# Softmax denominator divided out after the message matmul, in a graph attention layer on one core

### Which function is being tuned?

```python
h = relu(layernorm(x))
Qv, Ku = h @ W_Q.T, h @ W_K.T
score = einsum('md,md->m', Qv[dst], Ku[src]) / sqrt(128) * exp(-edge_weight)
keep = rank of score within its dst < 16
w = where(keep, exp(score - seg_max[dst]), 0)
denom = segment_sum(w, dst)
alpha = w / denom[dst]
agg = segment_sum(alpha[:, None] * (h[src] @ W_msg.T), dst)
out = x + relu(h @ W_self.T + agg)
```

### What was edited?

The 1/denominator leaves the three values per node that are spread to the edges (now two: minus the maximum, and the threshold). The reciprocal moves behind the edge weights on DVE. The message matmul `output` writes to its own PSUM area, and DVE multiplies its result by 1/denominator per node (`mix`). The W_self product is made at the head of `aggregate`, and ACT copies it from PSUM to SBUF (`Os`) just before it copies `Us`. One DVE product per edge tile set (`gr`) is gone, one DVE operation per node block (`mix`) is new.

```diff
@@ -114,8 +114,8 @@
         ms = sb("ms", [T, 128], i32)
         msf = sb("msf", [T, 128])
         carry = sb("carry", [NR, 1])
-        cmask = sb("cmask", [NR, NR])
-        ctmp = sb("ctmp", [NR, NR])
+        cmask = Z[0:NR, 2 * RUN + 800:2 * RUN + 800 + NR]
+        ctmp = Z[0:NR, 2 * RUN + 800 + NR:2 * RUN + 800 + 2 * NR]
         pad = sb("pad", [4, CAP])
         pad16 = sb("pad16", [1, CAP], i16)
         dst16 = sb("dst16", [NR, RUN], i16)
@@ -165,7 +165,6 @@
         dx = sb("dx", [128, TP])
         ed = sb("ed", [128, TP])
         ge = sb("ge", [128, TP])
-        gr = sb("gr", [128, TP])
         DEG = sb("DEG", [128, B])
         CNT = sb("CNT", [128, B])
         pen = sb("pen", [128, SLOT])
@@ -178,11 +177,13 @@
         wk = sb("wk", [128, SLOT])
         den = sb("den", [128, 1])
         rden = sb("rden", [128, 1])
-        V = sb("V", [128, 3])
-        Vr = sb("Vr", [128, 3])
-        V3 = sb("V3", [128, 3, 3], bf16)
-        we = sb("we", [128, TP, 3])
+        V = sb("V", [128, 2])
+        Vr = sb("Vr", [128, 2])
+        V3 = sb("V3", [128, 3, 2], bf16)
+        we = sb("we", [128, TP, 2])
+        rd = sb("rd", [128, 2])
         Us = sb("Us", [128, 128])
+        Os = sb("Os", [128, 128])
         ob = [sb(f"ob{q}", [128, 128]) for q in range(2)]
 
         def weighted(b):
@@ -203,7 +204,7 @@
         FC = 16 + 128
 
         pAW = pb("pAW")
-        pA, pW = pAW[:, 0:128], pAW[:, 128:128 + 9 * T].rearrange("p (t i v) -> p t i v", i=3, v=3)
+        pA, pW = pAW[:, 0:128], pAW[:, 128:128 + 6 * T].rearrange("p (t i v) -> p t i v", i=3, v=2)
         pBC = pb("pBC")
         pB, pC = pBC[:, 0:128], pBC[:, 128:256]
         pG = [pb(f"pG{g}") for g in range(3)]
@@ -211,6 +212,7 @@
         pHM, pL = pS[:, 160:160 + TP], pS[:, 192:192 + TP]
         pU = pb("pU")
         pO = pU[:, 128:256]
+        pM = pU[:, 256:384]
         pT = pb("pT")
 
         def gx(g):
@@ -244,17 +246,17 @@
         s_fg = sem("s_fg")
         s_tick = sem("s_tick")
 
-        SEL = ["deg", "pen", "Shm", "Sl", "Sm", "m8a", "top", "mr1", "m8b", "thr", "cnt", "rec", "Vh", "Vr", "Vm", "Vl"]
+        SEL = ["deg", "pen", "Shm", "Sl", "Sm", "m8a", "top", "mr1", "m8b", "thr", "cnt", "Vh", "Vr", "Vm", "Vl"]
         VM = Line(sem("VM"), [f"s{g}" for g in range(5)] + ["r0", "r1", "sd", "sh", "sr", "sm", "sl", "sw", "D"])
-        VW = Line(sem("VW"), SEL + ["we", "dx", "ge", "gr", "w"])
-        VF = Line(sem("VF"), ["fin"])
+        VW = Line(sem("VW"), SEL + ["we", "dx", "ge", "w", "rec"])
+        VF = Line(sem("VF"), ["mix", "fin"])
         VA = Line(sem("VA"), ["idx", "dec", "D01"])
         VB = Line(sem("VB"), ["Gr", "Gl"])
         VO = Line(sem("VO"), ["O0", "O1", "O2"])
         PG = Line(sem("PG"), ["Gx0", "Gx1", "Gx2", "Gx3"])
         PX = Line(sem("PX"), ["Gx4"])
         PT = Line(sem("PT"), [f"T{g}" for g in range(5)])
-        PM = Line(sem("PM"), ["agg0", "agg1", "agg2", "agg3", "out"])
+        PM = Line(sem("PM"), ["self", "agg0", "agg1", "agg2", "agg3", "out"])
         PS_ = Line(sem("PSc"), ["Sc"])
         PW = Line(sem("PW"), ["Wx"])
         PA = Line(sem("PA"), ["mT"])
@@ -264,7 +266,7 @@
         AX_ = Line(sem("AX"), ["den"])
         AE = Line(sem("AE"), ["ed"])
         AT = Line(sem("AT"), [f"T{g}" for g in range(5)])
-        AU = Line(sem("AU"), ["U"])
+        AU = Line(sem("AU"), ["self", "U"])
         AM = Line(sem("AM"), ["P0", "P1", "P2", "P3"])
         AB = Line(sem("AB"), ["hT", "Gh", "Gm"])
 
@@ -862,7 +864,10 @@
                 eng.wait_ge(s_xb[q], 16 * (b // 2 + 1))
                 if b >= 2:
                     eng.wait_ge(s_st[q], 16 * (b // 2))
-                yield VF.mark(eng.scalar_tensor_tensor(ob[q][R, :], pO[R, :], 0.0, xb[q][R, :], ALU.max, ALU.add), b, "fin")
+                VW.wait(eng, b, "rec")
+                yield VF.mark(eng.scalar_tensor_tensor(ob[q][R, :], pM[R, :], rd[R, q:q + 1], Os[R, :], ALU.mult, ALU.add), b, "mix")
+                VF.wait(eng, b, "mix")
+                yield VF.mark(eng.scalar_tensor_tensor(ob[q][R, :], ob[q][R, :], 0.0, xb[q][R, :], ALU.max, ALU.add), b, "fin")
 
             def scores(b):
                 if b < RAW:
@@ -941,9 +946,7 @@
                 after("thr")
                 yield sel("cnt", eng.tensor_scalar(over[R, :], Sm[R, :], V[R, 1:2], 0.0, ALU.is_ge, ALU.add,
                                                    accum_out=CNT[R, b:b + 1]))
-                eng.wait_ge(AX_.sem, AX_.at(b, "den"))
-                yield sel("rec", eng.reciprocal(V[R, 2:3], den[R, :]))
-                after("rec")
+                after("thr")
                 yield sel("Vh", eng.tensor_copy(V3[R, 0, :], V[R, :]))
                 after("Vh")
                 yield sel("Vr", eng.tensor_tensor(Vr[R, :], V[R, :], V3[R, 0, :], ALU.subtract))
@@ -959,11 +962,11 @@
                 yield VW.mark(eng.tensor_tensor(dx[:, :], sd[b % 2][:, :], we[:, :, 0], ALU.add), b, "dx")
                 yield VW.mark(eng.tensor_tensor(ge[:, :], sd[b % 2][:, :], we[:, :, 1], ALU.is_ge), b, "ge")
                 VW.wait(eng, b, "ge")
-                yield VW.mark(eng.tensor_tensor(gr[:, :], ge[:, :], we[:, :, 2], ALU.mult), b, "gr")
                 eng.wait_ge(AE.sem, AE.at(b, "ed"))
                 AM.wait(eng, b - 1, "P3")
-                VW.wait(eng, b, "gr")
-                yield VW.mark(eng.tensor_tensor(w[:, :], gr[:, :], ed[:, :], ALU.mult), b, "w")
+                yield VW.mark(eng.tensor_tensor(w[:, :], ge[:, :], ed[:, :], ALU.mult), b, "w")
+                eng.wait_ge(AX_.sem, AX_.at(b, "den"))
+                yield VW.mark(eng.reciprocal(rd[R, b % 2:b % 2 + 1], den[R, :]), b, "rec")
 
             def then(*parts):
                 for p in parts:
@@ -1127,6 +1130,7 @@
             VS.wait(eng, "cp")
             def mixed(b):
                 PM.wait(eng, b, "agg3")
+                AU.mark(eng.activation(Os[0:NB, :], pO[0:NB, :], ACT.Copy), b, "self")
                 AU.mark(eng.activation(Us[:, 0:NB], pU[:, 0:NB], ACT.Copy), b, "U")
 
             def best(b):
@@ -1247,8 +1251,7 @@
 
             def output(d):
                 AU.wait(eng, d, "U")
-                eng.matmul(pO[0:NB, :], lhsT=hT[d % 5][:, 0:NB], rhs=WsT[:, :], start=True, stop=False)
-                PM.mark(eng.matmul(pO[0:NB, :], lhsT=Us[:, 0:NB], rhs=WmT[:, :], start=False, stop=True), d, "out")
+                PM.mark(eng.matmul(pM[0:NB, :], lhsT=Us[:, 0:NB], rhs=WmT[:, :], start=True, stop=True), d, "out")
 
             def gather_weights(b):
                 VW.wait(eng, b, "Vl")
@@ -1260,6 +1263,7 @@
 
             def aggregate(d):
                 VF.wait(eng, d - 1, "fin")
+                PM.mark(eng.matmul(pO[0:NB, :], lhsT=hT[d % 5][:, 0:NB], rhs=WsT[:, :], start=True, stop=True), d, "self")
                 for k, g in enumerate((0, 1, 2, 3) if d < B - 1 else (2, 0, 3, 1)):
                     if d < B - 1 or g < 2:
                         AM.wait(eng, d, f"P{g}")
```

### What did one profiled run look like?

One profiled execution on the slowest core, in us unless ns is written; L12 is line 12 of the kernel. 1 busy time (PEld: TensorE's weight loads), 2 busy tenths in 40 slices (PEclk: granted clock), 3 DMA queues, 4 the chain that ended last, 5 costly groups with the idle time before them and its releaser, 6 DMA issues.

```text
span 2603.0 us, 48360 instructions
## 1 busy us (share of the span) xinstructions
PE 1536.9 (59%) x15213; PEld 1409.1 (54%) x15214; DVE 1483.2 (57%) x5024; ACT 1044.9 (40%) x3276; POOL 1491.9 (57%) x1577
## 2 busy tenths in 40 slices
PE   0156656666666666565656656566665665656656
PEld 0146656656555556555555555555564555556555
DVE  5465656666555555555555555555564555555555
ACT  2564434444434344343433433344343343433433
POOL 5554545555555555655555556555665565566563
PEclk9967878777777776777767677677776767777777
DMA  6722222222222222222222222222222222222221
GB/s 193 219 74 61 80 69 77 77 77 75 69 78 79 67 79 70 77 70 76 79 67 79 69 77 80 66 79 70 77 80 66 79 70 76 75 71 81 77 58 32
DMA packets 120706, 206.66 MB, mean 79 GB/s; under 512 B 32268, under 2 KB 75922, under 8 KB 120252
## 3 DMA queue, kind: packets, MB, share of 16 engines
q0 software_dynamic: 50192, 103.42, 15.5%
q1 hardware_dynamic: 69627, 97.27, 11.7%
q10 hardware_dynamic: 626, 2.84, 0.3%
HBM read 186.96 MB, written 16.44 MB: 78 GB/s over the span
## 4 chain that ended last, share of the span: by engine, by line
PE 29%; another core or an unknown queue 24%; issue 13%; ACT 9%; DVE 6%; POOL 3%; DMA 2%; ACTq 2%; POOLq 0%; DVEq 0%
PE pU L1269 12%; PE pS L1276 5%; ACT OT L1115 4%; PE pT L1244 3%; ACT X L1142 3%; PE pT L1233 3%; DVE Dm L912 2%; PE pG L1233 2%; PE pS L1233 2%; ACTq L1124 1%; POOL X L606 1%; POOL E L606 1%; DMA X<-H_table,idx 1%; ACT ex L1134 1%
## 5 line engine op out<-in xcount | busy, mean ns | idle before, releaser
L606 POOL DMA_INDIRECT X<-H_table,idx x662 | 627.6, 948 | 461.8 <-issue 191.4
L1244 PE MATMUL pT<-identb,O 125*128 125x128 bf16 x1800 | 240.2, 268 | 685.3 <-ACT OT L1115 423.8
L606 POOL DMA_INDIRECT E<-H_table,idx x437 | 413.8, 947 | 304.5 <-issue 140.1
L1142 ACT ACTIVATE X<-OT,w 128x125 f32<-128x125 bf16 x1792 | 530.0, 386 | 37.7 <-DVE w L966 35.7
L1244 PEld LDWEIGHTS pT<-identb,O 125*128 125x128 bf16 x1800 | 148.1, 116 | 732.4 <-ACT OT L1115 450.3
L606 POOL DMA_INDIRECT Z<-H_table,idx x403 | 382.5, 949 | 276.7 <-issue 109.9
L1115 ACT ACTIVATE OT<-pT 128x512 bf16<-128x512 f32 (+1 forms) x500 | 276.1, 552 | 647.5 <-remote 397.1
L945 DVE RECIPROCAL V<-den 125x1 f32<-125x1 f32 x100 | 16.4, 164 | 678.1 <-ACT ex L1134 585.6
L1233 PE MATMUL pG<-G,O 125*128 125x128 bf16 x3600 | 327.5, 256 | 2.6 <-issue 2.6
L1233 PEld LDWEIGHTS pG<-G,O 125*128 125x128 bf16 x3600 | 285.6, 118 | 4.2 <-issue 4.0
L888 DVE TENSOR_REDUCE s<-X 128x8 f32<-128x1024 f32 x200 | 268.6, 1343 | 0.0
(11 more groups left out here) (196 smaller groups left out, 2494.3 us busy)
## 6 DMA issues: line engine op xcount, KB each, us to landing
rawi<-D_table SPq DMA_DIRECT2D x50, 576.0 KB
ewt<-D_table SPq DMA_DIRECT2D x50, 576.0 KB
X<-H_table,idx POOLq DMA_INDIRECT x662
E<-H_table,idx POOLq DMA_INDIRECT x437
Z<-H_table,idx POOLq DMA_INDIRECT x403
hb<-H_table SPq DMA_DIRECT2D x100, 62.5 KB
xb<-in_x SPq DMA_DIRECT2D x100, 62.5 KB
out<-ob SPq DMA_DIRECT2D x100, 62.5 KB
```

The costliest lines, as they stand in the source:

```text
L606: return eng.indirect_dma_start(out=Et[q][:, t * 128:(t + 1) * 128], out_offset=None, in_=x if b < RAW else H, in_offset=bass.IndirectOffs ...
L1142: last = eng.activation(weighted(c)[:, t * 128:t * 128 + NB], OT[c % 3][:, t, 0:NB], ACT.Copy, scale=w[:, t:t + 1])
L1244: last = eng.matmul(pT[:, k * 128:(k + 1) * 128], lhsT=O[b % 3][0:NB, t * 128:(t + 1) * 128], rhs=identb[0:NB, :], start=True, stop=True)
```

### How long did it take before?

| quantity | before |
| --- | --- |
| time, median of 3 (range) | 2038.85 us (2035.07 to 2042.71) |
| span of the profiled execution | 2603.0 us |
| PE busy | 1536.9 us (59%) |
| DVE busy | 1483.2 us (57%) |
| POOL busy | 1491.9 us (57%) |
| ACT busy | 1044.9 us (40%) |
| DMA engines, mean share in the loop | about 0.26 |
| granted TensorE clock, mean | 0.742 |

### Faster or slower?

Run time stayed within half a per cent, down by 0.27%.

| | before | after |
| --- | --- | --- |
| time, median of 11 | 2038.85 us (2034.43 to 2042.71) | 2033.38 us (2031.05 to 2035.80) |
| ratio, 95% interval | 1 | 0.9973 (0.9964 to 0.9982) |
| span of the profiled execution | 2603.0 us | 2031.3 us |
| PE / DVE / ACT / POOL busy | 1536.9 / 1483.2 / 1044.9 / 1491.9 us | 1406.6 / 1488.7 / 1073.4 / 1492.5 us |
| granted TensorE clock, mean | 0.742 | 0.866 |

The change makes the kernel faster by 0.27%, 5.5 us. I had forecast 44 us. The two spans must not be subtracted, nor the busy times and clocks compared: the profile of before was an execution stretched by 28%, the profile of after was not stretched at all.

What follows compares the result with a forecast made beforehand. The prediction took a ring of VectorE, ScalarE and TensorE to hold the loop, with POOL capping the gain at about 1,955 us. It summed 2038.85 less 60 plus 15 to 1995 us, range 1945 to 2045 us.

Steps and rivals of the forecast that it cites:

- a ring between VectorE, ScalarE and TensorE: Within a block: no engine is busy all the time; these three wait for each other and hold the loop.
- Up to 4.1 us a block of waiting for the denominator goes: VectorE's reciprocal waits for ScalarE's denominator, 472.5 us in all; removal lets the spread start earlier, gaining 50 to 100 us.
- the sum had 60: Forecast total: 2038.85 us less 60 for the removed wait, plus 15 for added work, predicted as 1995 us.
- POOL caps the gain: Gathers on POOL: about 1,440 from 119.4 us, 1.25 us apart, plus some 35 us, a floor of about 1,955 us.
- One more ScalarE copy and a small addition on VectorE: Added copy of about 0.28 us, mostly under TensorE's first turned group, and small VectorE work: 0 to 20 us together.
- The rival of the prediction: POOL already paces, wait moves to gathers' landing, copy delays turned tiles 0.2 us a block: 2060 us; slower chance 0.13.

### Why was the prediction wrong: the pace of the gathers?

**What decided the outcome.** The prediction began with: the loop is held by a ring between VectorE, ScalarE and TensorE. That step failed. The kernel is paced by GpSimd (POOL), before and after. POOL issues 1,502 indirect gathers from the h table, at best 0.95 us each with 0.30 us between. Before, in a profile that was not stretched, they run from 105.5 to 2009.1 us, and only 28 us of that is idle time beyond 0.30 us a gather. After, they run from 102.9 to 2002.1 us, with 24 us. The work behind the last gather takes 29 us in both. That sum is the span: 102.85 + 1899.27 + 29.18 = 2031.3 us. The change took no work off POOL, so it could win only in the few stops and the start. With one gather a block left out (92 of them), the kernel before fell by 93 us and the changed one by 103 us; with all gathers in, no edit moved either kernel by more than 10 us. The measured 2033.4 us lies inside the range I gave, 1945 to 2045 us, but only because the range was wide enough to hold no change at all; the outcome within 0.5% had a chance of 0.17.

**"Up to 4.1 us a block of waiting for the denominator goes, 0.5 to 1 us of it stays as gain, 50 to 100 us in all."** The wait was there and its removal is the whole gain, but the size was off by about ten. Putting this one wait back into the changed kernel took it from 0.9973 to 1.0007 of the kernel before, from 2033.4 to 2041.1 us: about 7 us, where the sum had 60. The term was sized from an execution stretched to 2603 us, against a timed 2039 us. There it read 389.0 us in 300 to 1900 us; in an unstretched execution of the same program the same query reads 22.0 us. I had started from a wait that was mostly made by the stretching. Behind it, the ring of the other engines had slack: DVE stood 229.2 us in that stretch for gathers that had not landed, 2.8 us for each of some 81 blocks.

**"POOL caps the gain; floor about 1,955 us."** This was the right suspect with a wrong count. I took 1,440 gathers, the 15 unconditional ones in each of 96 blocks; the profile page of before listed 662 + 437 + 403 = 1,502 from the h table. The difference is 62 conditional gathers of the tiles behind a block's first sixteen. With the right count the prediction's own sum is 119.4 + 1,502 x 1.25 + 35 = 2031.9 us, 7 us under the timed 2038.85. So a forecast of 44 us was excluded by rows at hand. The unstretched execution gives the room more exactly: 1,502 gathers were busy 1425.0 us, 1,501 gaps of 0.30 us are 450.3 us, and with the first gather at 105.5 us and the tail of 29.5 us the floor is 2010.3 us, 28 us under its span of 2038.6 us. The first error pointed to a big gain, the second hid that there was no room for it.

**"One more ScalarE copy and a small addition on VectorE, 0 to 20 us."** Nothing was seen of it. The copy alone, added to the kernel before with three gathers a block left out, moved it from 1811.3 to 1807.2 us, within the intervals. DVE was busy for 1491.3 us in the unstretched execution before and for 1488.7 us after, so no addition shows there. ACT's busy time rose from 1057.5 to 1073.4 us, in time it spent waiting anyway.

**The rival of the prediction** (POOL already sets the pace outside the profile, the wait moves to the landings, and the copy costs 0.2 us a block, 2060 us) was right in its first two parts and wrong in the third. In 300 to 1900 us the 22.0 us for the denominator are gone, and DVE's waits at the first products of a block's scores grew by 28 us, from 360.6 to 389.0 us.

**What the change is worth without the cap.** With three gathers a block left out of both, the changed kernel takes 1752.1 us and the one before 1811.3 us: 59 us, 3.3%. Putting the wait back gives 1814.7 us. So the removed wait is worth about what I forecast, in a kernel whose POOL has 276 fewer gathers to issue. Even there it is won on POOL: its idle time beyond 0.30 us a gather is 144 us before, 86 us after and 134 us with the wait put back. With the wait put back the granted clock was lower too, and what part of the 59 us goes through the clock was not separated.

**What stays open.** The spans of the two unstretched profiles differ by 7.3 us: 2.7 us in the time of the first gather from the h table, 4.2 us in idle time of POOL beyond 0.30 us a gather, 0.3 us in the tail. The start varied between 100.5 and 105.5 us over all unstretched profiles with no order by kernel, so that share may be chance. One stop is not chance, the longest one of POOL, ahead of block 7, the first that uses a gather buffer again. Before, after, and after with the wait put back, all with every gather in (start us, us, idle before):

```profile
176.58 0.94 POOL L606 DMA_INDIRECT E<-H_table,idx  x1 [8.85 <-issue]
...
174.05 0.94 POOL L608 DMA_INDIRECT E<-H_table,idx  x1 [7.36 <-issue]
...
175.03 0.94 POOL L608 DMA_INDIRECT E<-H_table,idx  x1 [8.89 <-issue]
```

It took 8.85 to 8.89 us in all six unstretched profiles of kernels that wait for the denominator (with the marks in), and 7.36 to 7.47 us in the three that don't. So some 1.5 us of POOL's idle time goes with the wait there, once in the whole run. Without the marks that tie the gathers to the other engines the two kernels still differ by 4.3 us, so for most of the gain these marks are not the route; which waits of POOL are was not settled.

### What carries over to other kernels?

Compare the span of a profile with the timed runs before reading a wait from it. Where they differ as here, by 28%, idle times don't hold, and the wait to be removed must not be sized from them. Of the durations, those of POOL and DVE held within 1% (0.95 us a gather in both), but TensorE's did not: it was busy for 1536.9 us in the stretched execution and for 1416.9 us in the other, at clocks of 0.742 and 0.851. Find the engine whose gaps hardly ever exceed their least value, multiply its own pace by its own count from the page, add the start and the tail, and hold the timed result against that sum; here it left 28 us. Busy share is no measure of this: POOL was full at 73%. To learn what a change of the ring is worth, lighten the suspected engine equally in both kernels.

### What did the runs show of the hardware?

The same program left a trace of 2603.0 us and one of 2038.6 us. The stretched one had a granted TensorE clock of 0.742 against 0.851, and some 579 us of idle time beyond 0.30 us between gathers on POOL against 28. No run shows what stretched it.

The gap of 0.30 us between gathers was the least in every trace, and taking away one of the wait instructions ahead of most gathers left its median at 0.31 us. The busy time of a gather, 0.95 us, is not its transfer: in the chain of after, one gather landed 2.64 us after its start (below), and the other pieces of this kind in that chain from 900 to 1100 us lasted 1.71 to 4.82 us. This agrees with the Trainium skill, page "Perfetto Trace Analysis", section "DMA Instruction — SWDGE (GPSIMD)", by which such an instruction's span ends when its descriptors are generated, not when the data has moved. In the chain of waits after (start us, us, what):

```profile
1038.09 2.64 DMA E<-H_table,idx
1040.73 2.52 issue
1043.25 0.69 DVE X L888
...
1053.27 2.19 PE pS L1280 x18
```

With three gathers a block left out, the granted clock, a mean over the span, was 0.892 to 0.897 in the four executions without the wait for the denominator and 0.833 to 0.843 in the six with it, in kernels that differ in that wait alone. TensorE was busy for 1328.1 us at 0.897 and for 1382.9 us at 0.841. So a wait of about 1 us a block on VectorE came with a lower TensorE clock; whether the clock then added to the time was not tested.
